# Scores and values of a small attention in two 64-row tiles, with four masked copies instead of eight

### What does this kernel compute?

```python
def _L1_attn_ref(x, W_attn, b_attn, W_proj, b_proj, score_gain):
    q, k, v = jnp.split(x @ W_attn + b_attn, 3, axis=-1)
    q, k, v = (to_heads(q), to_heads(k), to_heads(v))        # b, 16 heads, 16 tokens, 16
    s = jnp.einsum('bhtd,bhsd->bhts', q, k)
    s = s - s.mean(axis=-1, keepdims=True)
    mad = jnp.abs(s).mean(axis=-1, keepdims=True) + 1e-06
    s = s / mad * score_gain
    s = jnp.where(causal[None, None], s, jnp.asarray(-1000.0, s.dtype))
    r = jnp.maximum(s, 0.0) ** 4
    att = r / (r.sum(axis=-1, keepdims=True) + 1e-06)
    y = jnp.einsum('bhts,bhsd->bhtd', att, v)
    return y.transpose(0, 2, 1, 3).reshape(B, T, C) @ W_proj + b_proj

h = patch_embedding(x)
h = h + _L0_attn_ref(_layernorm(h), ...)
h = h + _L0_ffn_ref(_layernorm(h), ...)
h = h + _L1_attn_ref(_layernorm(h), ...)
h = h + _L1_ffn_ref(_layernorm(h), ...)
```

### Which lines change?

The 128 rows are split into two halves of 64 rows (4 heads for the scores, 4 images for the values). One masked copy now serves both halves, with a mask that repeats after 64 partitions (`half_of`), so that four copies are enough; ScalarE makes all four, and GpSimd's `qp` and `ap` are gone. Each matmul becomes two, of 64 rows and 64 output columns instead of 128 and 128, and each half writes a PSUM bank of its own. The mask on VectorE becomes two instructions, and the evacuations of ScalarE read both banks. The staging of the ternary weights moves to other buffers and is loaded by two transfers, `xT` has four buffers of its own, and all five order lists are new.

```diff
-        q_blocks = sb("q_blocks", [P, CT, HPC, CHUNK])
-        att_blocks = sb("att_blocks", [P, TT, IPT, HID])
+        q_blocks = sb("q_blocks", [P, CT, GROUP, CHUNK])
+        att_blocks = sb("att_blocks", [P, GROUP, TT * HID])
...
-        xT = [sb(f"xT{i}", [P, PK, CHUNK])[:, :, :] for i in range(2)]
-        xT += [flat2(gated[i][:, :, :])[:, 0:PK * CHUNK].rearrange("p (k t) -> p k t", t=CHUNK) for i in range(2)]
+        xT = [sb(f"xT{i}", [P, PK, CHUNK])[:, :, :] for i in range(XT_BUFS)]
...
-            "gate": q_blocks[:, 0, :, :].rearrange("p a b -> p (a b)"),
-            "up": q_blocks[:, 1, :, :].rearrange("p a b -> p (a b)"),
-            "down": att_blocks[:, 0, :, :].rearrange("p a b -> p (a b)"),
+            "gate": q_blocks[:, :, :, :].rearrange("p a b c -> p (a b c)"),
+            "up": flat2(gated[0][:, :, :]),
+            "down": flat2(att_blocks[:, :, :]),
...
-                    for g in range(HPC // 2, HPC):
-                        ins = pool.tensor_scalar(q_blocks[:, :, g, :], qT[b][:, :, :], image_sb[:, g:g + 1], 1.0,
-                                                 ALU.mult, ALU.mult)
-                    ins.then_inc(q_upper, 1)
...
-                    for g in range(HPC // 2):
-                        ins = act.activation(q_blocks[:, :, g, :], qT[b][:, :, :], ACT.Copy, scale=image_sb[:, g:g + 1])
-                    ins.then_inc(q_lower, 1)
+                        for r in range(HALVES):
+                            act.wait_ge(*banks.full("scores", c - 1, r))
+                    for g in range(GROUP):
+                        ins = act.activation(q_blocks[:, :, g, :], qT[b][:, :, :], ACT.Copy, scale=half_sb[:, g:g + 1])
+                    ins.then_inc(q_placed, 1)
...
-                                    ins = pe.matmul(banks.at(op, c)[32 * j:32 * j + 32, t * HID + ct * P:t * HID + (ct + 1) * P],
-                                                    k_par[e][b][:, ct, t * P + 32 * j:t * P + 32 * j + 32],
-                                                    q_blocks[:, ct, :, image * SEQ:(image + 1) * SEQ],
-                                                    start=(e == 0), stop=(e == 1))
-                    ins.then_inc(banks.ready_of(op, c), 1)
+                                    for r in range(HALVES):
+                                        rows = slice(r * P // 2, (r + 1) * P // 2)
+                                        first = (t * CT + ct) * GROUP * SEQ
+                                        ins = pe.matmul(banks.at(op, c, r)[32 * j:32 * j + 32, first:first + GROUP * SEQ],
+                                                        k_par[e][b][rows, ct, t * P + 32 * j:t * P + 32 * j + 32],
+                                                        q_blocks[rows, ct, :, image * SEQ:(image + 1) * SEQ],
+                                                        start=(e == 0), stop=(e == 1))
+                                        if (t, ct, e, j) == (TT - 1, CT - 1, 1, 3):
+                                            ins.then_inc(banks.ready_of(op, c, r), 1)
...
+                                    for r in range(HALVES):
+                                        rows, out_first = slice(r * P // 2, (r + 1) * P // 2), (ct * TT + t) * GROUP * SEQ
+                                        ins = pe.matmul(banks.at(op, c, r)[32 * j:32 * j + 32, out_first:out_first + GROUP * SEQ],
+                                                        v_par[e][b][rows, t, ct * P + 32 * j:ct * P + 32 * j + 32],
+                                                        att_blocks[rows, :, first:first + SEQ],
+                                                        start=(e == 0), stop=(e == 1))
...
-                    vec.scalar_tensor_tensor(att[b][:, :, :].rearrange("p t (h s) -> p (t h) s", s=SEQ), per_image(banks.at("scores", c)),
-                                             0.0, causal_sb[:, None, :].to_broadcast([P, TT * HEADS, SEQ]), ALU.max, ALU.mult
-                                             ).then_inc(banks.out_of("scores", c), 1)
+                    for r in range(HALVES):
+                        ins = vec.scalar_tensor_tensor(per_image(att[b][:, r, :]), per_image(banks.at("scores", c, r)[:, 0:HID]), 0.0,
+                                                       causal_sb[:, None, :].to_broadcast([P, HID // SEQ, SEQ]), ALU.max, ALU.mult)
+                    ins.then_inc(banks.out_of("scores", c, 0), 1)
```

More of the change, by code:

```diff
@@ L29 @@
 HPC = P // HD
+GROUP = HPC // 2
+HALVES = 2
 CONV = ("conva", "convb", "convc", "convd")
@@ L57 @@
[L57 to L71, removed]
@@ L72 @@
-    da.6:5 t4b.6:2 t4a.7:7 t4b.7:6 db.6 da.7:0 db.7
+    patch.0:0 tturn0.0:1 patchb.0 tmm0.0 patch.1:2 patchb.1 tturn1.0 turn0.0:3 patch.2:4 tmm1.0 v.0:5 u.0:6
+    tturn2.0 turn0.1:7 patchb.2 tmm2.0 u.1:0 tturn3.0 v.1:2 tmm3.0 wsum.0:3 turn0.2:5 patch.3:6 u.2:7 v.2:4
+    patchb.3 patch.4:0 patch.5:2 patchb.4 patchb.5 wo.0:1 wo.1:3 patch.6:5 patch.7:4 turn1.0:7 patchb.6 u1.0:6
+    turn1.1:1 ffa.0:67 u1.1:3 patchb.7 ffb.0:67 u2.0:1 turn0.3:3 u2b.0 ffa.1:67 v2.0:0 wo.2:3 ffb.1:67 u2.1:1
+    v.3:0 turn2.0:3 u2b.1 turn1.2:6 u.3:7 k.0:0 v2.1:3 q.0:1 u1.2:6 vv.0:7 ffa.2:01 turn0.4:6 turn2.1:3
@@ new lines @@
+    scores.0:01 k.1:7 sumsa.0:3 q.1:6 sumsb.0 u2.2:0 ffb.2:67 spread.0:1 wo.3:3 scores.1:67 u2b.2 vv.1:1 av.0:67
+    v2.2:3 proj.0:0 sumsa.1:1 turn1.3:6 sumsb.1 v.4:7 turn2.2:3 spread.1:0 u1.3:6 u.4:1 turn3.0:7 k.2:3 g0.0:60
+    q.2:1 g1.0:73 vv.2:6 g2.0:17 g3.0:36 av.1:01 scores.2:01 proj.1:3 sumsa.2:6 ffa.3:01 t4a.0:7 sumsb.2 t4b.0:3
+    ffb.3:01 spread.2:6 da.0:7 u2.3:3 db.0 wo.4:0 turn3.1:1 av.2:67 u2b.3 g0.1:12 v2.3:6 g1.1:73 proj.2:0
+    turn1.4:1 g2.1:76 turn0.5:2 g3.1:31 u1.4:7 v.5:2 turn2.3:0 ffa.4:67 k.3:3 turn3.2:1 q.3:2 ffb.4:67 g0.2:03
@@ new lines @@
+    u2.4:1 u.5:2 t4a.1:6 u2b.4 vv.3:7 t4b.1:2 g1.2:61 da.1:0 scores.3:23 db.1 g2.2:67 sumsa.3:1 g3.2:23 sumsb.3
+    wo.5:0 v2.4:6 spread.3:2 turn0.6:5 u.6:3 v.6:1 turn1.5:5 av.3:67 u1.5:0 proj.3:2 turn2.4:3 t4a.2:1 ffa.5:56
+    k.4:7 t4b.2:0 da.2:3 u2.5:1 ffb.5:56 db.2 q.4:2 u2b.5 vv.4:7 scores.4:56 v2.5:0 sumsa.4:3 turn0.7:2 wo.6:4
+    v.7:7 sumsb.4 u.7:1 turn3.3:5 turn2.5:6 spread.4:2 g0.3:07 k.5:3 g1.3:15 q.5:6 g2.3:42 turn1.6:0 g3.3:13
+    vv.5:6 u1.6:4 av.4:01 ffa.6:45 proj.4:2 ffb.6:01 scores.5:67 u2.6:3 wo.7:4 u2b.6 sumsa.5:5 v2.6:2 t4a.3:0
@@ new lines @@
+    t4b.3:1 turn1.7:3 da.3:4 sumsb.5 u1.7:6 db.3 ffa.7:23 turn3.4:7 ffb.7:01 spread.5:6 u2.7:5 g0.4:23 turn2.6:7
+    g1.4:46 u2b.7 g2.4:01 k.6:7 v2.7:4 q.6:5 g3.4:62 vv.6:0 av.5:34 turn2.7:7 scores.6:56 k.7:1 sumsa.6:2 q.7:0
+    sumsb.6 t4a.4:3 proj.5:4 spread.6:7 t4b.4:5 scores.7:01 da.4:6 vv.7:2 sumsa.7:3 av.6:45 turn3.5:7 sumsb.7
+    proj.6:0 g0.5:12 spread.7:4 g1.5:57 db.4 g2.5:31 g3.5:02 av.7:45 turn3.6:7 proj.7:3 g0.6:01 g1.6:45 g2.6:27
+    g3.6:60 t4a.5:4 da.5:2 turn3.7:3 t4b.5:6 g0.7:50 g1.7:41 db.5 g2.7:73 g3.7:65 t4a.6:4 da.6:0 t4b.6:7 db.6
@@ L73 @@
+    t4a.7:1 t4b.7:2 da.7:6 db.7
 """
 ACT_TEXT = """
[L75 to L79, removed]
@@ L85 @@
-    sqa.7 sqb.7 aa.6 s3.5 s2.5 gqa.4 gqb.4 yt.6 aa.7 yt.7 gqa.5 gqb.5 xqt.6 s0.6 s1.6 s2.6 s3.6 xqt.7 s0.7 s1.7
+    tsilu.0 tdecay.0 tact0.0 wabs0.0 wabs1.0 zt0.0 tact1.0 vs.0 us.0 zt0.1 wabs2.0 tact2.0 us.1 vs.1 zt0.2 ta0.0
+    ta1.0 ta2.0 vs.2 us.2 tern0.0 tern1.0 tern2.0 zt1.0 low.0 zt1.1 hida.0 low.1 hidb.0 zt0.3 low2.0 hida.1
+    hidb.1 vs.3 zt2.0 low2.1 zt1.2 us.3 ke.0 qe.0 low.2 qa.0 hida.2 zt2.1 zt0.4 sabs.0 sqa.0 ke.1 sqb.0 qe.1
+    qa.1 hidb.2 aa.0 sabs.1 low2.2 sqa.1 sqb.1 yt.0 zt1.3 vs.4 zt2.2 low.3 us.4 xqt.0 aa.1 ke.2 s0.0 qe.2 s1.0
@@ new lines @@
+    qa.2 s2.0 s3.0 yt.1 sabs.2 sqa.2 sqb.2 hida.3 gqa.0 gqb.0 hidb.3 aa.2 xqt.1 yt.2 low2.3 s0.1 s1.1 zt1.4 s2.1
+    zt0.5 s3.1 low.4 vs.5 zt2.3 hida.4 ke.3 xqt.2 qe.3 qa.3 hidb.4 us.5 gqa.1 low2.4 s0.2 gqb.1 s1.2 sabs.3
+    sqa.3 s2.2 sqb.3 s3.2 zt0.6 aa.3 us.6 vs.6 zt1.5 yt.3 low.5 zt2.4 gqa.2 hida.5 ke.4 gqb.2 hidb.5 qe.4 qa.4
+    low2.5 sabs.4 sqa.4 sqb.4 zt0.7 vs.7 us.7 xqt.3 zt2.5 s0.3 aa.4 s1.3 ke.5 qe.5 s2.3 zt1.6 qa.5 s3.3 low.6
+    yt.4 hida.6 hidb.6 sabs.5 low2.6 sqa.5 gqa.3 sqb.5 zt1.7 gqb.3 low.7 hida.7 xqt.4 hidb.7 aa.5 zt2.6 s1.4
@@ L86 @@
+    low2.7 s0.4 s2.4 ke.6 qe.6 s3.4 qa.6 yt.5 zt2.7 sabs.6 ke.7 sqa.6 sqb.6 qe.7 qa.7 gqa.4 gqb.4 sabs.7 aa.6
+    sqa.7 sqb.7 yt.6 xqt.5 s0.5 s1.5 aa.7 s2.5 s3.5 yt.7 xqt.6 s0.6 s1.6 s2.6 s3.6 gqa.5 xqt.7 gqb.5 s0.7 s1.7
     s2.7 s3.7 gqa.6 gqb.6 gqa.7 gqb.7
@@ L88 @@
 DVE_TEXT = """
[L89 to L103, removed]
+    tap0.0 tstat0.0 tnorm0.0 sgn.0 tgamma.0 tcopy0.0 embed.0 tstat1.0 z0.0 tnorm1.0 embed.1 tcopy1.0 z0.1
@@ new lines @@
+    tstat2.0 tnorm2.0 tcopy2.0 embed.2 tcopy3.0 z0.2 ttaps.0 wmean.0 conva.0 conva.1 convb.0 convb.1 convc.0
+    convc.1 convd.0 convd.1 gateo.0 tb0.0 gateo.1 tb1.0 embed.3 addwo.0 addwo.1 z1.0 tb2.0 conva.2 z1.1 convb.2
+    z0.3 convc.2 embed.4 convd.2 z0.4 gateo.2 addv2.0 addwo.2 z2.0 z1.2 conva.3 convb.3 kpar.0 addv2.1 convc.3
```

(114 more changed lines are left out.)

33 lines of the change are left out of this document (10 added, 23 removed).

### Where does the old version spend its time?

How to read it: one execution, slowest core, us unless ns; L and a number is a source line. 1 busy time by engine, 2 the same in 40 slices (tenths; PEclk the granted TensorE clock), 3 DMA queues, 4 the chain that set the end, 5 groups by cost and what they waited for, 6 DMA issues and landing times. The chain is left out here.

```text
span 349.4 us, 7727 instructions
## 1 busy us (share of the span) xinstructions
PE 316.8 (91%) x2846; PEld 245.2 (70%) x2846; DVE 289.7 (83%) x818; ACT 205.6 (59%) x338; POOL 112.2 (32%) x165
## 2 busy tenths in 40 slices
PE   7899999999998999789899989797999999998735
PEld 5787888777776787467577767566776778676324
DVE  4435899999999747549799999899999859988993
ACT  4067703186484864686666644647748968693523
POOL 5211002533352842233341243026444442361100
PEclk9999999999999999899999999999999999999978
DMA  8999200000000000000000000000000000000001
GB/s 286 428 412 369 92 2 0 0 4 2 0 0 4 2 2 2 0 2 3 31 2 2 30 3 2 30 2 1 3 2 0 2 2 3 5 28 32 30 3 60
DMA packets 5461, 16.43 MB, mean 47 GB/s; under 512 B 512, under 2 KB 2736, under 8 KB 5040
## 3 DMA queue, kind: packets, MB, share of 16 engines
q1 hardware_dynamic: 5200, 15.80, 11.6%
q10 hardware_dynamic: 224, 0.15, 0.1%
HBM read 13.84 MB, written 2.10 MB: 46 GB/s over the span
## 5 line engine op out<-in xcount | busy, mean ns | idle before, releaser
L923 DVE SCALAR_TENSOR_TENSOR o<-v,taps,o 128x192 f32<-128x192 f32 (+14 forms) x240 | 71.0, 365 | 0.0
L397 POOL TENSOR_SCALAR ve<-mv 128x2 f32<-128x2 f32 x32 | 8.6, 269 | 136.1 <-DVE mv L821 135.9
L406 POOL TENSOR_TENSOR h<-h,by_row_sb 128x512 f32<-128x512 f32 x16 | 26.1, 1631 | 22.6 <-DVE z L829 22.6
L424 POOL TENSOR_SCALAR att_blocks<-att,by_part_sb 128x512 f32<-128x512 f32 x32 | 22.5, 721 | 28.7 <-issue 18.5
L589 PE MATMUL banks<-zT,attn_sb 128*128 128x256 f32 x128 | 31.2, 387 | 0.0
L829 DVE TENSOR_SCALAR z<-h,mv,rstd 128x256 f32<-128x256 f32 x64 | 27.1, 464 | 4.7 <-POOL rstd L400 4.1
L589 PE MATMUL banks<-zT,mixer_sb 128*128 128x256 f32 x128 | 30.6, 385 | 0.0
L415 POOL TENSOR_SCALAR q_blocks<-qT,by_part_sb 128x512 f32<-128x512 f32 x32 | 24.7, 791 | 15.9 <-ACT qT L511 15.7
L436 ACT ACTIVATE zT<-banks 128x512 f32<-128x512 f32 x24 | 14.4, 600 | 24.0 <-PE banks L647 23.5
L489 ACT ACTIVATE hid<-banks,by_part_sb 128x256 f32<-128x256 f32 x64 | 25.2, 483 | 5.2 <-PE banks L673 5.1
L589 PEld LDWEIGHTS banks<-zT,attn_sb 128*128 128x128 f32 x128 | 23.5, 190 | 4.5 <-issue 0.8
(11 more groups left out here) (152 smaller groups left out, 716.6 us busy)
## 6 DMA issues: line engine op xcount, KB each, us to landing
gated<-in_x SPq DMA_DIRECT2D x4, 768.0 KB, 7.9
xT<-in_x SPq DMA_DIRECT2D x3, 768.0 KB, 8.5
q_blocks<-in_w_gate_up SPq DMA_DIRECT2D x1, 2048.0 KB, 14.5
out<-h SPq DMA_DIRECT2D x8, 256.0 KB, 2.1
att_blocks<-in_w_down SPq DMA_DIRECT2D x1, 1024.0 KB, 16.5
attn_sb<-in_attn SPq DMA_DIRECT2D x1, 1024.0 KB, 10.6
wp_sb<-in_w_patch SPq DMA_DIRECT2D x3, 256.0 KB, 3.7
xT<-in_x SPq DMA_DIRECT2D x3, 256.0 KB, 4.3
```

The lines of the kernel that those rows point to most:

```text
L406: pool.tensor_tensor(h[g][:, :, :], h[g][:, :, :], bias[:, None, :].to_broadcast([P, TT, HID]), ALU.add).then_inc(biased[n], 1)
L424: ins = pool.tensor_scalar(att_blocks[:, :, g, :], att[b][:, :, :], image_sb[:, g:g + 1], 1.0, ALU.mult, ALU.mult)
L923: link(vec.scalar_tensor_tensor(dst[:, :, lag:], src[:, :, 0:SEQ - lag], tap, dst[:, :, lag:], ALU.mult, ALU.add))
```

### What were the times without the change?

| what | value |
| --- | --- |
| median of 3 runs | 351.6 us (351.21 to 352.28) |
| profiled execution, its own time | 351.17 us |
| its span | 349.4 us |
| TensorE busy | 316.8 us (91%), 2846 matmul records |
| VectorE busy | 289.7 us (83%) |
| ScalarE busy | 205.6 us (59%) |
| GpSimd busy | 112.2 us (32%) |
| mean granted clock of TensorE | 0.985 |

### What was predicted before the run?

TensorE and VectorE were taken to share the limit from 105 us on. Matmuls at no net change, under 1 us from GpSimd and 1 to 2 us net from the new order gave likeliest 350 us, range 341 to 362.

### Faster or slower?

The kernel now needs 2.6% more time.

The changed kernel takes 360.3 us (359.1 to 363.0), the kernel before 351.5 us in the same comparison: the ratio is 1.026 with an interval of 1.020 to 1.032. The change makes the kernel slower by about 9 us.

What follows compares the result with a forecast made beforehand.

Steps and rivals of the forecast that it cites:

- What bounds the kernel: Scores and values, from 105 us on: TensorE and VectorE share the limit; relieving GpSimd is worth under 1 us.
- The new order of all engines: All engines, ternary weights loaded earlier, with room in VectorE's 17 idle us between 105 and 160 us: 1 to 2 us net.
- The mask on VectorE as two instructions: Masking of scores and values on VectorE: two instructions, perhaps 0.1 us more each chunk.
- If row and column tiles overlap together, 128 records at about half of 27 ns make 1.8 us: nothing gained, nothing lost.: TensorE's batches of scores and values: doubled, half-width records take 1.8 us against about 1.75 us before, so no change.
- The prediction's 1.75 us for the old batch: TensorE's scores before the change: a batch of 64 records, starting 27 ns apart, takes about 1.75 us.
- a way to a slower kernel, at about 362 us: TensorE's scores and values: if 27 ns is the record pace, batches take 3.5 us, adding 28 us; slower overall had 0.42.

### Why was the prediction wrong?

The main cause of the slowdown is the number of instructions in each batch of scores and values. Doubling the matmuls there makes TensorE run out of instructions in the middle of a batch: six of the 16 batches stop, for 9.9 us together, and the kernel takes 360.3 us instead of 351.5 us. Four kernels with the same new order of operations and the same four masked copies show it. Three of them leave something out of the result (with 128 rows the two halves are not kept apart, with 64 rows and 64 records the odd places are missing), but all stream the same number of columns in a batch. The sums run over the 16 batches of scores and values, from first start to last end, in the profiled executions:

| matmuls of scores and values | 64 records a batch | 128 records a batch |
| --- | --- | --- |
| 128 rows | 347.8 us; batches 31.3 us, no stop | 361.0 us; batches 43.1 us, 8 stops, 9.0 us |
| 64 rows | 341.3 us; batches 18.6 us, no stop | the change: 360.3 us; batches 36.2 us, 6 stops, 9.9 us |

From left to right the same columns are streamed in twice as many pieces. That costs 13.2 us with 128 rows and 19.0 us with 64 rows. The batches themselves grow by 11.8 us and by 17.6 us. With 64 rows some 5 us of that is pace and not stops: a batch without a stop takes 1.47 us instead of 1.15. From top to bottom, the tiles gain 6.5 us where there are 64 records, and 0.7 us, which the spread of the runs covers, where there are 128.

Point by point:

- What bounds the kernel: TensorE and VectorE from 105 us on, GpSimd not. Right as far as the runs go: GpSimd's busy time fell from 112.2 to 65.8 us, and the kernel became slower. What the 47 us of copies taken from GpSimd are worth by themselves no run shows.
- The new order of all engines, put at 1 to 2 us net: the right sign, sized too low. With the matmuls put back to 128 rows and 128 columns, and the order, the copies and the reserved banks as in the change, the kernel took 347.8 us against 351.6 us, a gain of about 4 us.
- The mask on VectorE as two instructions: expected at 0.1 us more a chunk. It is 16 times 0.419 us instead of 8 times 0.684 us, which is 0.15 us a chunk. Right in kind, and small.
- "If row and column tiles overlap together, 128 records at about half of 27 ns make 1.8 us: nothing gained, nothing lost." This is the step that failed, though the overlap it asked for came, and better than forecast: records start 10 ns apart, and a batch without a stop takes 1.47 us against 1.95 us before. (The prediction's 1.75 us for the old batch leaves out the tail of the last records.) What the sum put at nothing is the supply of instructions: the stops took 9.9 us. TensorE's records per packet of its instruction queue come to 5,692 / 23 = 247 before and 7,730 / 31 = 249 after. A batch of 256 records (matmuls and weight loads) empties about one packet. In the changed kernel a batch of the scores stopped for 2.43 us with 117 of its 128 matmul records started, and the one DMA packet near it is an instruction packet at the beginning of the stop. At each of the six stops TensorE goes on 2.3 to 2.4 us after such a packet has started.
- The prediction named a way to a slower kernel, at about 362 us. The size is right by luck, for the mechanism is wrong. It supposed that 27 ns is the shortest distance between records. They follow at 10 ns, until there are none left. The difference matters for what to do: at 27 ns nothing would help but fewer records, whereas the 64-row tiles with half the records run a batch in 1.15 us.
- The granted clock was not in the sum. In the profiled execution of the changed kernel it fell to half of full speed (1.2 GHz) at 146.4 us, after TensorE had stood still for 2.0 us inside a batch and then for another 1.0 us, and stayed there for 20.5 us. That execution is the slowest of four (363.0 us, mean clock 0.948); the others, at 0.971 to 0.976, took 359.1 to 360.5 us, which puts this fall at some 3 us there, as an estimate. It is not the main cause: the 128-row kernel with 128 records had a clock of 0.981, near the 0.985 of before, and took 361.0 us, and the 64-row kernel with 64 records had 0.973 and took 341.3 us.

On the supply of instructions the Trainium skill has a passage: "Runtime: NRT & Kernel Launch", section "Instruction fetch mechanics", says that an engine's instructions come in 16 KiB blocks of 256 by a DMA queue of its own, and that the crossing from block to block is mostly hidden. The trace agrees with the size (0.51 MB in 31 packets) and with the queue. It does not agree with "mostly hidden" where 256 records run in 1.5 to 2 us: there a stop at a crossing took 0.2 to 2.4 us.

Where the stops sit explains why they are rare in the old order, where the 128-row matmuls in twice the records had only 2 stops (2.3 us) and lost 1.6 us. The stops come after fixed numbers of TensorE instructions. The changed kernel stops after 831, 1,202, 1,329, 1,577, 2,065 and 3,175 weight loads. The 128-row kernel with 128 records has stops after the same six numbers, and even in the old order one of the two comes after 2,064 (the other after 3,548). Between the first and the last of the six lie 4,688 records and 19 instruction packets, 247 records a packet: the stops sit at the ends of packets. Counted on from there, which is an estimate, a packet ends between records 86 and 117 of a batch in ten batches of the new order; six of these stop in the change and eight with 128 rows. In the old order it does so in two batches, the two that stop.

Not settled: why two to four of these ten batches run through, since no run shifted the packets against the batches. Cutting each batch of the change but one in two, with another operation in between, brought the stops from 9.9 down to 6.2 us. The kernel still took longer (364.9 us). ScalarE waited 12.7 us longer there for the results of the batches, but that this is the reason is not shown. Open as well is most of the step from 347.8 us (128 rows, 64 records) to the 360.3 us of the change: the batches are 4.9 us of these 12.5 us. In the profiled executions, which lie 16.2 us apart, 8.3 us of the difference arise between 146.5 and 170.6 us, where the clock of the change was low.

### What carries over to other kernels?

Before a matmul is cut into more and smaller pieces, count the instructions as well as the columns: a burst of 256 TensorE instructions in under 2 us can end in a stop of up to 2.4 us, which the profile marks "issue" and which ends 2.3 to 2.7 us after a packet of the instruction queue has started. Six to eight of 16 such bursts stopped in the new order, and two in the old. Tiles pay when they keep the count: the same columns in 64 records instead of 128 were worth 19.0 us here. An average rate hides this; look at the densest stretch.
